# Vision block with experts: b1 as a row of W1, nine expert tiles placed in the drain, W1 chunks two per image

**Trace summary.** One profiled execution on the slowest core, in us unless ns is written; L12 is line 12 of the kernel. 1 busy time (PEld: TensorE's weight loads), 2 busy tenths in 40 slices (PEclk: granted clock), 3 DMA queues, 4 the chain that ended last, 5 costly groups with the idle time before them and its releaser, 6 DMA issues.

```text
span 320.0 us, 6559 instructions
## 1 busy us (share of the span) xinstructions
PE 266.3 (83%) x1507; PEld 226.3 (71%) x1508; DVE 229.3 (72%) x658; ACT 130.9 (41%) x269; POOL 184.9 (58%) x276
## 2 busy tenths in 40 slices
PE   0376999998999988330299999999999999869996
PEld 0244988987889878230188887877878788559996
DVE  4934575987688576536158888888888988858894
ACT  1322758654674574340022332332332333246661
POOL 0006669698788788878413233233277777788820
PEclk9997999999999999955589999999999999969999
DMA  6665475265442661798224544564544443399922
GB/s 198 179 249 163 184 247 158 76 218 172 148 133 77 226 198 66 216 363 293 89 69 133 172 140 142 179 198 148 174 139 148 148 164 132 137 374 383 402 84 70
DMA packets 32884, 57.51 MB, mean 180 GB/s; under 512 B 4766, under 2 KB 23982, under 8 KB 32622
## 3 DMA queue, kind: packets, MB, share of 16 engines
q1 hardware_dynamic: 24256, 39.76, 38.9%
q0 software_dynamic: 4656, 14.46, 12.0%
q10 hardware_dynamic: 3950, 3.04, 3.0%
HBM read 38.45 MB, written 20.63 MB: 185 GB/s over the span
## 4 chain that ended last, share of the span: by engine, by line
PE 61%; POOL 12%; DMA 8%; DVE 7%; issue 5%; SPq 4%; ACT 2%; DVEq 0%; ACTq 0%; POOLq 0%
PE bank L1234 31%; PE both L1266 8%; PE both L1094 6%; POOL rows_in L659 5%; PE bank L1103 4%; PE both L1219 3%; POOL w_lo L630 2%; PE bank L1258 2%; SPq L365 2%; PE bank L1192 2%; POOL rstd L645 2%; DMA w_raw<-w1T 2%; DMA pair<-by_token 1%; DMA work<-consts 1%; DMA rows_in<-pads 1%
## 5 line engine op out<-in xcount | busy, mean ns | idle before, releaser
L1234 PE MATMUL bank<-w_hi,xT 128*128 x312 | 107.4, 409 | 1.4 <-DVE xT L1013 1.4
L1234 PEld LDWEIGHTS bank<-w_hi,xT 128*128 128x128 f32 x312 | 59.2, 190 | 14.9 <-issue 2.1
L1234 PE MATMUL bank<-w_lo,xT 128*128 x156 | 62.2, 399 | 0.0
L563 ACT ACTIVATE e_b<-e_b 128x512 f32<-128x512 f32 x39 | 24.7, 633 | 84.5 <-DVE e_b L1021 84.5
L1094 PE MATMUL both<-gray_r,front_w 128*128 128x512 f32 x144 | 42.3, 444 | 15.3 <-DVE gray_r L779 15.3
L630 POOL TENSOR_TENSOR w_lo<-w_raw,w_hi 128x256 fp32r<-128x256 f32 x64 | 48.7, 793 | 0.0
L1094 PEld LDWEIGHTS both<-gray_r,front_w 128*128 128x128 f32 x144 | 29.3, 212 | 21.6 <-issue 12.8
L710 POOL DMA_INDIRECT by_token<-e_a,work x20 | 19.5, 977 | 38.2 <-DVE work L1011 37.2
L710 POOL DMA_INDIRECT by_token<-work x19 | 18.6, 976 | 27.4 <-DVE work L1011 25.6
L1021 DVE TENSOR_TENSOR e_b<-bank,b_all 128x512 f32<-128x512 f32 x39 | 26.9, 691 | 9.8 <-issue 5.2
L1234 PEld LDWEIGHTS bank<-w_lo,xT 128*128 128x128 f32 x156 | 29.9, 192 | 5.4
(11 more groups left out here) (147 smaller groups left out, 511.6 us busy)
## 6 DMA issues: line engine op xcount, KB each, us to landing
w_raw<-w1T SPq DMA_DIRECT2D x16, 512.0 KB, 4.3
pair<-by_token SPq DMA_DIRECT2D x16, 512.0 KB, 6.1
shared<-x SPq DMA_DIRECT2D x8, 768.0 KB, 6.9
e_in<-rows_in SPq DMA_DIRECT2D x38, 129.0 KB, 2.1
b_all<-b SPq DMA_DIRECT2D x8, 512.0 KB, 9.2
resid<-work SPq DMA_DIRECT2D x8, 256.0 KB, 3.8
work<-resid SPq DMA_DIRECT2D x16, 128.0 KB, 2.4
out<-result ACTq DMA_DIRECT2D x16, 128.0 KB, 2.6
```

Of the source, the lines that this page charges most:

```text
L563: act.activation(e_b[:, p], e_b[:, p], ACT.Tanh, scale=0.5).then_inc(S["e_sig_made"], 1)
L1234: last = pe.matmul(ps[:, :], xT_e[:, p, g, k, :], (w1_hi, w1_lo)[f][:, ds(off + k * 2 * H + col, H)], start=(n == 0), stop=(n == 3 * KD - 1))
```

**Starting point.**

- time, median of 3 runs: 320.92 us (320.91 to 322.87)
- the profiled execution: 321.79 us, span 320.0 us
- TensorE (PE) busy: 266.3 us, 83%
- VectorE (DVE) busy: 229.3 us, 72%
- GpSimd (POOL) busy: 184.9 us, 58%
- ScalarE (ACT) busy: 130.9 us, 41%
- DMA: 57.51 MB, mean 180 GB/s
- chain that ended last: PE 61%, POOL 12%, DMA 8%, DVE 7%

**Computes.**

```python
def reference(x, scharr, Wq, bq, Wk, bk, Wv, bv, Wg, W1, b1, Wo, bo):   # x: 8 x 3 x 256 x 256
    gray = jnp.einsum('bchw,c->bhw', x, GRAY)[:, None]
    edges = conv_general_dilated(gray, scharr, (1, 1), 'SAME')           # two 3x3 filters
    h = jnp.abs(edges).sum(axis=1) / 2                                   # 8 x 256 x 256
    n = layernorm(h)
    q, k, v = n @ Wq.T + bq, n @ Wk.T + bk, n @ Wv.T + bv                # 16 blocks of 16 rows per image
    h = h + softmax(q @ k.T) @ v                                         # inside each block of 16 rows
    n = layernorm(h)                                                     # no scale, no shift: a row sums to 0
    score = softmax(n @ Wg.T)                                            # 8 experts
    top, at = top_k(score, 2); top = top / (top.sum(-1) + 1e-9)
    for e in range(8):                                                   # W1[e]: 1024 x 256
        a, b = split(n @ W1[e].T + b1[e], 2)
        out += ((a * sigmoid(b)) @ Wo.T + bo) * weight_of_e              # Wo: 256 x 512
    return h + out
```

**Change tried.** A normalised row sums to zero, so its last entry is minus the sum of the others. The last row of W1[e] (the base) is subtracted from the other 255, the last entry of each row is set to 1, and b1[e] takes the last row of W1[e]; Wg gets the same subtraction without a bias. The bias adds of the expert tiles go, and with them the table of all b1; in their place a base per expert is broadcast in the front, and VectorE subtracts it chunk by chunk. Second-half chunks come in three transfers (112, 15 and 1 rows), and chunks go two per image through step 5. After four images at least 9 full tiles exist (`SOON`): a first table is made in step 7, and tiles 0 to 8 are multiplied in the drain, on one pair of PSUM banks; the loop takes the other 30. The bias of the result moves from GpSimd to VectorE.

```diff
+SOON_IMAGES = 4
+SOON = -(-(SOON_IMAGES * SIZE * TOP - EXPERTS * (P - 1)) // P)
+LATE = MAX_TILES - SOON
...
-    SPLIT_AT = [(0, 1), (2, 3), (4, 5), (6, 7), (8,), (9,), (10,), (11,), (12,), (13,), (14, 15)]
+    SPLIT_AT = [(0, 1), (2, 3), (4, 5), (6, 7), (8, 9), (10, 11), (12,), (13,), (14,), (15,), ()]
...
         def load_chunk(c):
             if c >= NW:
                 sp.wait_ge(S["w1_hi_made"], c - NW + 1)
-            sp.dma_start(w1_raw(c), w1_chunk(c)).then_inc(w1_in[c % NW], 16)
+            e, k = divmod(c, KD)
+            if k == 0:
+                if e == EXPERTS - 1:
+                    sp.wait_ge(S["conv_done"], 2 * IMAGES)
+                elif e >= 2:
+                    sp.wait_ge(S["w1_based"], KD * (e - 1))
+                sp.dma_start(base_of(e), w1T[D - 1, e, :].partition_broadcast(P)).then_inc(base_in[e % 2], 16)
+                sp.dma_start(w1_raw(c), w1T[0:P, e, :]).then_inc(w1_in[c % NW], 16)
+            else:
+                for lo, hi in ((0, P - 16), (P - 16, P - 1)):
+                    sp.dma_start(w1_raw(c)[lo:hi], w1T[P + lo:P + hi, e, :]).then_inc(w1_in[c % NW], 16)
+                sp.dma_start(w1_raw(c)[P - 1:P], b1[e:e + 1, :]).then_inc(w1_in[c % NW], 16)
...
         def split_high(c):
-            act.wait_ge(w1_in[c % NW], 16 * (c // NW + 1))
+            act.wait_ge(S["w1_based"], c + 1)
...
+        def w1_base(c):
+            e, k = divmod(c, KD)
+            dve.wait_ge(w1_in[c % NW], w1_in_of(c))
+            dve.wait_ge(base_in[e % 2], 16 * (e // 2 + 1))
+            rows = slice(0, P - k)
+            dve.tensor_tensor(w1_raw(c)[rows], w1_raw(c)[rows], base_of(e)[rows], ALU.subtract).then_inc(S["w1_based"], 1)
...
+        def e_product(j, p, a):
+            dve.wait_ge(S["e_sig_made"], j + 1)
+            dve.wait_ge(S["e_a_done"], j + 1)
+            if j >= 4:
+                dve.wait_ge(e_stored[j % 4], 16 * (j // 4))
+            dve.scalar_tensor_tensor(e_out[j % 4], e_b[:, p], 1.0, a[:, :], ALU.add, ALU.mult).then_inc(S["e_out_made"], 1)
...
+            if s < IMAGES:
+                for c in SPLIT_AT[s]:
+                    w1_base(c)
+            if s == SOON_IMAGES + 3:
+                soon_table()
+            if s == IMAGES:
+                w1_base(CHUNKS - 2)
+            if s == IMAGES + 1:
+                e_low(1, 1, soon_et[1])
+                e_product(0, 0, ps_a[0])
...
             if s == IMAGES:
-                sp.wait_ge(S["xT_done"], IMAGES)
                 sp.wait_ge(S["conv_done"], 2 * IMAGES)
-                sp.wait_ge(S["v_made"], IMAGES)
-                load_b1(range(0, EXPERTS - 1))
+                sp.wait_ge(S["tables_made"], 1)
+                for n in range(NX):
+                    sp.wait_ge(scattered[n], 16 * 4 * len(range(n, SOON_IMAGES, NX)))
+                for j in range(2):
+                    load_rows(sp, row_of(sp, j), j)
...
                 project(u, 1, ps_k, "k_done")
+                if s == IMAGES:
+                    e_transpose(0, 0, soon_et[0])
...
+                if s == IMAGES:
+                    pe.wait_ge(S["h_made"], 2 * IMAGES)
+                    need = chunks_for(0)
+                    soon_gate_half(0, 0, need)
...
+            if s == IMAGES + 1:
+                soon_half(1, 1, need)
+                e_transpose(2, 0, soon_et[0])
+                need = chunks_for(2)
+                soon_gate_half(2, 0, need)
+                soon_half(2, 0, need)
+                e_transpose(3, 1, soon_et[1])
                 rank(s - 3)
...
+        for j in range(4, SOON):
+            need = chunks_for(j)
+            if 4 < j < SOON - 1:
+                e_transpose(j + 1, (j + 1) % 2, soon_et[(j + 1) % 2])
+            soon_gate_half(j, j % 2, need)
+            soon_half(j, j % 2, need)
+            if j == 4:
+                e_transpose(5, 1, soon_et[1])
+        pe.wait_ge(S["tables_made"], 2)
...
-        for j in range(MAX_TILES):
-            pool.wait_ge(S["e_row_made"], j + 1)
-            pool.wait_ge(S["e_out_made"], j + 1)
-            pool.indirect_dma_start(
-                by_token, bass.IndirectOffsetOnAxis(ap=e_row[:, j:j + 1], axis=0),
-                e_a[j % 4], None).then_inc(e_stored[j % 4], 16)
...
-            if j >= MAX_TILES - 1 - TILES and (MAX_TILES - 1 - j) % 2 == 0 and j < MAX_TILES - 1:
-                c_bias((j - (MAX_TILES - 1 - TILES)) // 2)
...
+        for j in range(3, MAX_TILES):
+            e_scatter(j)
```

More of the change, by code:

```diff
@@ L126, in _build @@
     NB = 4
-    w1_hi, pair_all = overlaid(
-        EXPERTS * WE, [("w1_hi", EXPERTS * WE, F32R)], [("pair", TILES * TOP * H, F32)])
+    w1_hi, pair_all, _, base_all = overlaid(
+        EXPERTS * WE, [("w1_hi", EXPERTS * WE, F32R)], [("pair", TILES * TOP * H, F32)],
+        [("w1_hi_most", LAST, F32), ("base", 4 * H, F32)])
+    base = [base_all[:, 0:2 * H], base_all[:, 2 * H:4 * H]]
     w1_lo, w1_raw_all, result_all, weighed_all = overlaid(
@@ L266, in _build @@
     res_stored = [sem(f"res_stored{i}") for i in range(4)]
+    base_in = [sem(f"base_in{i}") for i in range(2)]
     e_loaded = [sem(f"e_loaded{i}") for i in range(2)]
+    c_res = [sem(f"c_res{i}") for i in range(2)]
     e_stored = [sem(f"e_stored{i}") for i in range(4)]
@@ L291, in w1_raw, with w1_in_of, base_of @@
         return w1_raw_all[:, c * 2 * H:(c + 1) * 2 * H]
-    def w1_chunk(c):
-        return w1T[(c % KD) * P:(c % KD + 1) * P, c // KD, :]
+    def w1_in_of(c):
+        return 16 * (1, 3)[c % KD] * (c // NW + 1)
+    def base_of(e):
+        return base_late[:, :] if e == EXPERTS - 1 else base[e % 2]
     def zero_behind(queue, e):
@@ L365, in halo, with load_next @@
                         sp.dma_start(halo_in[9 * t + p0:9 * t + p0 + 3, t, :].bitcast(F32), wide).then_inc(S["halo_moved"], 16)
+        def load_next(j):
+            r = row_of(sp, j)
+            sp.wait_ge(S["e_T"], j - 1)
+            sp.wait_ge(S["e_row_made"], j - 1)
+            load_rows(sp, r, j % 2)
         sp.wait_ge(S["halo_zeroed"], 1)
@@ L396, in _ @@
             zero_behind(sp, e)
[L397 to L407, removed]
+        for j in range(7, SOON):
+            load_next(j)
+        sp.wait_ge(S["tables_made"], 2)
+        sp.wait_ge(S["regions_zeroed"], 16 * (MAX_TILES - LEAST_TILES))
+        sp.wait_ge(padded[0], 16 * EXPERTS // 2)
+        sp.wait_ge(padded[1], 16 * EXPERTS // 2)
+        for n in range(NX):
+            sp.wait_ge(scattered[n], 16 * 4 * scatters(n))
+        for j in range(SOON, SOON + 4):
+            load_next(j)
         sp.wait_ge(S["counts_made"], 1)
@@ L410, in _ @@
             sp.wait_ge(res_stored[n], 16 * IMAGES // 4)
[L411 to L425, removed]
+        for j in range(SOON + 4, MAX_TILES):
+            load_next(j)
+            t = j - SOON - 4
+            if t < TILES:
+                if t >= 2:
+                    sp.wait_ge(c_res[t % 2], 16 * (t // 2))
+                sp.dma_start(res_in[:, t * D:(t + 1) * D], resid[t * P:(t + 1) * P, :]).then_inc(c_res[t % 2], 16)
+            if t == TILES:
+                sp.dma_start(wo_raw, woT.rearrange("(k p) e -> p k e", p=P)).then_inc(S["wo_in"], 16)
         counts = [sp.value_load(real_at[0:1, p:p + 1], min_val=16 * (LEAST_TILES // 4), max_val=16 * ((MAX_TILES + 3) // 4))
@@ L462, in normalise @@
             for t in range(2):
-                last = act.activation(dst[:, t, 0:D], rows[:, t, :], ACT.Identity, bias=shift_by[:, norm, t:t + 1],
+                cols = slice(0, D - norm)
+                last = act.activation(dst[:, t, cols], rows[:, t, cols], ACT.Identity, bias=shift_by[:, norm, t:t + 1],
                                       scale=rstd[:, norm, t:t + 1])
@@ L471, in xn2T_copy, with e_high, e_gate @@
             act.activation(xn2T, ps_xn2T[:, :].rearrange("p (k n) -> p k n", k=KD), ACT.Copy).then_inc(S["xn2T_made"], 1)
+        def e_high(j, p, et, first=False):
+            act.wait_ge(S["e_T"], j + 1)
+            if not first:
+                act.wait_ge(S["e_a_done"], j - 1)
+            act.activation(xT_e[:, p, 0], et.rearrange("p (k n) -> p k n", k=KD), ACT.Copy).then_inc(S["e_hi"], 1)
+        def e_gate(j, p, b, first=False):
+            act.wait_ge(S["e_b_done"], j + 1)
+            if not first:
+                act.wait_ge(S["e_out_made"], j - 1)
+            act.activation(e_b[:, p], b[:, :], ACT.Tanh, scale=0.5).then_inc(S["e_sig_made"], 1)
         act.wait_ge(S["bands_made"], 6)
@@ L520, in _ @@
                                        bias=bias, scale=(-1.0, 1.0)[n]).then_inc(S[made], 1)
+            if s == IMAGES:
+                e_high(0, 0, soon_et[0], True)
+            if s == IMAGES + 1:
+                e_gate(1, 1, ps_b[0], True)
+                e_high(2, 0, soon_et[0])
+            if s == IMAGES + 2:
+                e_gate(3, 1, ps_b[0])
             if live(s - 3):
@@ L534, in _ @@
                 normalise(1, xn2[u % NX], h_all[:, u % 4], u, "rstd2_made", "xn2_made")
+            if s == IMAGES:
```

(169 more changed lines are left out.)

221 lines of the change are left out of this document (111 added, 110 removed).

**Estimate beforehand.** It took TensorE to bound the expert loop and a hole to lie at 126 to 157 us; 320.9 - 31 (gains) + 13 (front and drain costs) = 303 us, 8 in 10 between 292 and 314.

**After the run.** Change in run time: +2.8%.

The changed kernel takes 332.0 us (328.16 to 333.19 in four runs) against 321.59 us for the kernel before: 1.0279 times, interval 1.0174 to 1.0384. It is slower by 9 to 10 us, where 303 us was forecast.

The account below looks back on a forecast made before the run.

Parts of the forecast that it names:

- loop shorter by nine tiles, and no opening at the lower clock: Expert loop: nine tiles at 3.01 us leave it, 27.1 us, and it no longer opens at the lower clock, about 1.5 us.
- last stage: End of kernel: GpSimd loses the result's bias and VectorE two adds per tile, bringing the last scatter forward, 2 us.
- first chunk and base in pieces: Front: the first chunk's landing, 4.94 us on the chain, becomes 2 to 4 us longer.
- second W1 chunk per image in steps 4 and 5: Front: GpSimd splits two more chunks before the last images; no size of its own was given.
- perhaps 6 us show: Front: 16 VectorE base subtractions, 18.6 us in all, against 13.8 us of VectorE waiting for the convolution; perhaps 6 us show.
- the late tiles open perhaps 4 us later by that alone: Drain: tiles 4 to 8 come behind the last ranks, so the late tiles open perhaps 4 us after 157 us.
- The way to the other side that the prediction named: Drain: tiles and transfer waits between the last image's steps stretch routing; with the slower front 35 us back, 325 us; slower 0.04.
- the 9 us that the forecast had put on the front: Front: cost of the base subtractions, perhaps 6 us, and of the first chunk's later landing, 2 to 4 us.

**Why the prediction was wrong.**

**The cause.** The gain came as forecast; the costs ahead of the loop were 43.3 us where 13 were forecast. Two of them carry the miss. The 16 subtractions of the base on VectorE stand on the chain of the front, and the nine early tiles lengthen the drain by nearly what they take out of the loop. To leave out the subtractions alone is enough to make the kernel faster than before. With all the new transfers but without the subtractions the last convolution came at 114.9 us instead of 127.7, and the kernel took 316.2 us instead of 332.0, 0.972 times before. With the subtractions but without those transfers it came at 128.3 us, and the kernel took 326.8.

| term | forecast, us | measured, us |
|---|---|---|
| loop shorter by nine tiles, and no opening at the lower clock | -28.6 | -28.4 |
| last stage | -2 | -3.6 |
| subtractions in the front | 6 | 12.8 |
| first chunk and base in pieces | 2 to 4 | 3.2 |
| second W1 chunk per image in steps 4 and 5 | no price | 3.5 |
| drain longer, so that the late tiles open later | 4 | 24.6 |

The 12.8 us are 127.7 - 114.9. The transfers (3.2) and the chunks (3.5) were measured without the subtractions; the changed kernel with its chunks as before was not run. The front without all three is 0.8 us shorter than the front of before, and with that the front's terms come to its 18.7 us.

**The step that failed first: "perhaps 6 us show".** The prediction priced the subtractions at 18.6 us and set against them the 13.8 us that VectorE waited for the convolution. The price was a little low: 19.4 us for the 14 in the front and 2.4 us for the last two. (It was scaled from 0.87 us on the chain; the whole of that operation took 0.95.) What was wrong is the idea that waits on one engine, summed over a stage, hide work put ahead of them. A subtraction is not free to slip into such a wait, for three things stand behind it. This is how the changed kernel's trace shows it: minimum, median and maximum in ns of the subtractions, who waited for them, and the same of GpSimd's low parts.

```profile
L841 DVE TENSOR_TENSOR w_raw<-w_raw,base x14: 1198/1228/1761, 22.9 to 127.0; 128x1024 f32<-128x1024 f32 x7, 127x1024 f32<-127x1024 f32 x7
...
who waited for it (us, times):
  ACT w_hi L479: 23.6, 15
...
L673 POOL TENSOR_TENSOR w_lo<-w_raw,w_hi x64: 716/735/1802, 31.2 to 170.1; 128x256 fp32r<-128x256 f32 x64
```

First, ScalarE's split of the chunk cannot start before it, and in ScalarE's order the gray copy of the next image comes after the split. So the next image's gray, halo and convolution wait too; the trace has 23.6 us of ScalarE idle on this line, where it was 6.2 us before, on the chunk's transfer. Second, VectorE's own sum over the edges is behind it. Third, GpSimd. Its low-part pieces take 716 ns at the least and up to 1802 ns; their mean went from 793 to 929 ns, 57.3 us in all instead of 48.7. It was 792 ns without the subtractions and 929 again with the subtractions but without the new transfers. Ten of the 64 pieces took over 1.7 us, and each of the ten overlaps a subtraction; no other piece took over 1.2. The subtractions suffer too: of the 14, five took 1.74 to 1.76 us, where the shortest took 1.20.

The Trainium skill (SBUF — State Buffer, "Who interferes with whom") says that a VectorE instruction with two SBUF inputs contends with a GpSimd instruction that reads SBUF, since its second input comes through the read interface that they share. By that rule this subtraction is the very form that disturbs the low parts, and the trace agrees: 929 ns with it, 792 ns without.

**GpSimd sets the pace from image 4 on.** Scatters begin there, and the chain of the front then runs through GpSimd's low parts and scatters. The distance between the second convolutions of images 4 and 5 is 19.1 us (77.69 to 96.79) in the changed kernel and 14.9 us (68.54 to 83.48) before; with two chunks per image but without the subtractions it is 14.3 us, so there too the subtractions are the cost. Half of their 12.8 us had come by image 4 (6.3), where the chain runs through the subtractions and ScalarE's gray copy; the rest came behind it, where GpSimd sets the pace. The second chunk shows one and two images later, at 2.3 and 1.2 us, together the 3.5 us of the table. The prediction had said in one clause that GpSimd splits two more chunks before the last images, and gave it no price of its own.

**The step that failed by most: "the late tiles open perhaps 4 us later by that alone".** Nine tiles are 27 us of TensorE, and this step had the drain hide 23 of them, since TensorE worked only 7.54 of its 31 us. In the changed kernel the way from the last convolution to the first late tile takes 74.9 us, 24.6 more than the 50.3 from there to the first tile before: the drain hid 2.5 us. Even on a front as short as before (without the base, chunks as before) it takes 67.1 us, 16.8 more, and 10 of the 27 are hidden. There the four tiles between the steps hold up the routing, for the ranks come 43.4 us after the last convolution instead of 34.9. The five behind the ranks cost another 8.4 us (23.8 from the ranks to the first late tile, 15.4 before). It is the same mistake as with VectorE's waits: TensorE's idle time in the drain lies between steps that wait for one another, and a tile put there delays the next step.

On the changed kernel's slower front the drain is longer by another 7.8 us, and TensorE's granted clock is lower: 0.85 from the last convolution to the ranks, where it was 1.00 on the quick front. The 24 projection matmuls of the last image took 4.82 us at a granted 0.60, against 3.08 us at 1.00 before. Ahead of the first tile behind the ranks TensorE did nothing for 1.7 us, at 0.50; that tile took 5.48 us, still at 0.50, the lower level of 1.2 GHz, where a later one took 2.80 us. Chain of the changed kernel, the tiles behind the ranks:

```profile
181.95 5.48 PE both L1262 x12
187.43 0.83 PE bank L1235 x4
188.26 0.92 issue
189.18 3.06 PE both L1262 x12
192.24 0.22 PE bank L1235 x2
192.46 2.80 PE both L1262 x12
```

**The way to the other side that the prediction named.** It was the nearer sum: 35 us given back and 325 us, where 43.3 us and 332.0 were measured. It had put the danger in tiles that stand between the last image's steps. They do stretch the routing, by 8 to 13 us (43.4 against 35.3 us from the last convolution to the ranks on the quick front, 52.4 against 39.9 on the slow one). But a kernel with all nine tiles behind the ranks was slower still, 336.1 against 332.0 us, and 313.2 against 305.2 us on the quick front, so between the steps is still the better place.

**What was right.** The loop lost 28.4 us, the last stage 3.6 us, GpSimd no longer having the bias there (23.74 us busy before, 0.95 after), and the later landing of the first chunk cost 3.2 us. Without the base and with the chunks as before, the kernel took 305.2 us. That it lies near the 303 forecast is luck: this kernel pays none of the 9 us that the forecast had put on the front, and 16.8 us instead of 4 in the drain. It also leaves the bias b1 out altogether, so it shows what the early tiles give without any bias, and not what they give with b1 brought in another way.

**Left open.** From the last convolution to the loop, kernels with the new transfers took longer than those without: 74.9 against 68.1 us with the subtractions, 72.2 against 65.7 without them. Their granted clock up to the ranks was lower too, 0.85 against 0.91 and 0.86 against 1.00. These are single executions, and whether the last expert's base and chunk, which come behind the last convolution, cost this time or the clock of those executions did, no run shows.

**What to carry to other kernels.**

Before setting new work against an engine's waiting time, ask for each instance what stands behind it, on that engine and on those that consume its result: with 13.8 us of waits to slip into, 12.8 us of some 19 us of subtractions still showed, because a copy for the next image was queued behind them. The same held for TensorE in the drain: of 27 us of tiles put into 23 us of idle time, 2.5 us were hidden, and 10 on a front as short as before. Look also at the engine beside it: an elementwise operation of VectorE with both inputs in SBUF made GpSimd's subtractions 17% longer, also where GpSimd set the pace. A saving in the loop and a cost in the front are two separate sums; measured apart, the early tiles with b1 left out gave 16 us here (321.6 to 305.2), and the way in which b1 was brought in, with its schedule, took 27 (305.2 to 332.0).

**What the runs showed of the hardware that was not expected.**

VectorE and GpSimd slow each other by far more than a few per cent of a piece: a 128x256 GpSimd subtraction that takes 716 ns took up to 1802 ns beside a 128x1024 subtraction of VectorE, and that one up to 1761 ns instead of 1198. In the kernel before, nine of the 64 GpSimd pieces took 1.17 to 1.26 us, each of them beside VectorE's weighted sums of the colours, which also have both inputs in SBUF.

TensorE's granted clock differed between kernels that give it the same work in the same order from the last convolution to the ranks: 1.00 without the base, 0.91 with the subtractions only, 0.86 with the transfers only, 0.85 in the changed kernel. What decided it, no run shows. Here is that stretch without the base and with the chunks as before, the columns as in the other tables by stretch.

```profile
108.00:152.00 44.00, 34.25 (x222) 29.14 (x220) 28.99 (x147) 20.51 (x48) 31.67 (x50) 1.00 0.35 118
```
